# Who splits the shared expert's weights: from GpSimd's multiply and subtract to VectorE's copy and subtract, ahead of the first self-attention scores

## The chip, the cores and the metric

The kernel runs on one NeuronCore of a Trainium2 chip. The metric is the device time of one execution in microseconds (us), lower is better. A core has five engines that run their own instruction streams and meet only through semaphores: TensorE (PE in the profile; PEld is its weight load), VectorE (DVE), ScalarE (ACT), GpSimd (POOL) and SyncE (SP), which here only issues DMAs.

## The reference

One Perceiver-style block over `x` of shape (8, 128, 512):

```python
x = x + cross_attention(layernorm(x), ctx_1024, Wq, Wk, Wv, Wo, bo)   # 8 heads of 64, context 8 x 2048 x 512
x = x + self_attention(layernorm(x), wq, wk_down, wv_down, wk_up, wv_up, wo)  # causal, 8 heads, 2 kv groups, latent 32
xt = layernorm(x)                                                     # 1024 tokens
probs = softmax(xt @ Wg); topv, topi = top_k(probs, 2)                # 8 experts, F = 1024
moe = sum over the two chosen experts e of weight * (gelu(xt @ Wu[e]) @ Wd[e])
shared = gelu(xt @ W1) @ W2
return x + shared + moe
```

All is float32. Where a matmul is done in the faster `float32r` form, an operand is split into a high part (the value rounded to float32r) and a low part (the value minus the high part), and three products replace one: high by high, low by high, high by low.

## The kernel before

`perceiver_block` runs three parts one behind the other: `cross_attention` (to about 1032 us), `self_attention` (about 1032 to 1230 us) and `experts`. The change lies in `self_attention`. There each engine has an order written out by hand. The work goes by sequences `s` = 0 to 7 of 128 tokens.

The head of `self_attention`: for each `s`, PE does the cross-attention's output product `out{s}`, DVE adds it to `x2` and normalises it (`add`, `norm`), GpSimd takes the root (`rstd ** -0.5`, L1137), PE turns the result round (`xT{s}`). Then PE folds the weights: it turns the query weights (`wqT0` to `wqT7`), makes `keys(0)`, `queries(0)` and `scores(0)`. The first thing that DVE does behind `norm(7)` is `maxes(0)` (L1615, L1618), which waits for `scores(0)`. ScalarE follows with `exps(0)` and `normalise(0)`, and PE with `turn_probs(0)`.

The loop over `s` (L1426 for PE): `turn_probs(s)`, `scores(s+1)`, `mix(s)`, `self_out(s)`, then DVE's `add` and `norm` (L1606, with GpSimd's root L1175 between them), `turn_norm` of `x3T{s}` (L1193 on PE), ScalarE's copy of it, and `gate(s)`, the routing logits. From `s` = 1 on, PE also does the shared expert for one earlier sequence at a time: `up_high` needs all four high parts of the up-weights (`hi_done` of 4), `up_low` the low ones, and `down_high` and `down_low`, first at `s` = 2, all eight chunks (`hi_done` and `lo_done` of 8). In the same loop DVE does the routing of the sequence before (`choose`, L1745 to L1754: the two largest, a cast of their indices at L1747, and `both` at L1750), and PE's `rank(s-1)` (L1326) waits for `both`.

The shared expert's weights `W1` and `W2` come in eight chunks of 128 x 1024 float32 (512 KB). SP loads chunk `i` into a raw room, and it is split into `hu`/`hd` (high) and `lu`/`ld` (low). The raw rooms are reused: chunks 0, 4 and 7 share one, 2 and 5 another, 3 and 6 another, 1 has its own. Rooms of chunks 2, 3, 5 and 6 lie in the self-attention's query weights `wq`, so SP waits for PE to be done with them; the head of `kl`, that GpSimd clears at L1159 once PE is done with the same weights, lies in the other half of `wq`. SP's order:

```python
for i in range(CH):
    if i == 0:
        await_filled(sp, f"out{B - 1}")
    if i == 2:
        await_filled(sp, f"wqT{SH - 1}")
    if i >= 4:
        sp.wait_ge(lo_done, (1, 3, 4, 5)[i - 4])
    sp.dma_start(raw_part(i, False), weight_source(up_ap[0], down_ap[0], i)).then_inc(raw_in[i], 16)
```

Before the change GpSimd does the splits: the high part as a multiply by a column of ones (L1165), the low part as a subtract (L1168). It does chunks 0 to 5 in a row as soon as they are there, chunk 6 behind the root of `s` = 0, and chunk 7 behind that of `s` = 1.

Of the kernel before, what the change touches and what calls it, by code (L numbers as in the profile page):

```python
# [5 lines left out]
F32 = mybir.dt.float32  # L6
F32R = mybir.dt.float32r
U32 = mybir.dt.uint32
ALU = mybir.AluOpType
# [3 lines left out]
P = 128  # L13
# [8 lines left out]
E, F = 8, 1024  # L22
# [19 lines left out]
CH = 8  # L42
# [12 lines left out]
def weight_chunk(up, down, i):  # L55

    if i < DC:
        return up[:, i, :]
    return down[:, 2 * (i - DC):2 * (i - DC) + 2, :].rearrange("p f n -> p (f n)")
# [846 lines left out]


def self_attention(nc, x_ap, bo, wxo, wxo_in, wq_ap, wkd_ap, wvd_ap, wku_ap, wvu_ap, wo_ap, wg_ap, up_ap, down_ap,
                   o_dram, o_early, stage, on, x2, xn3, logits, hu, hd, lu, ld, rowT_h, rowT_l, gT_h, gT_l, raw_in, hi_done, lo_done, one,
                   x_late, x_early, pair_ps, rows_dram, routing, added):  # L910


# [4 lines left out]
    with ExitStack() as ctx:  # L917
# [3 lines left out]
        def sem(name):  # L921
            return ctx.enter_context(nc.semaphore(name))
# [46 lines left out]
        def raw_part(i, flat=True):  # L969

            if i in (2, 3, 5, 6):
                part = wq[:, 2 + (i in (3, 6)), :]
                return part if flat or i < DC else part.rearrange("p (f n) -> p f n", f=2)
            part = wxo[:, 2:4, :] if i == 1 else wxo[:, 0:2, :]
            return part.rearrange("p f n -> p (f n)") if flat or i < DC else part
# [114 lines left out]
        rowTh_done = sem("rowTh_done2")  # L1090
        rowTl_done = sem("rowTl_done2")
        gTh_done = sem("gTh_done2")
        one_set = sem("one_set")
        on_set = sem("on_set")

        block = ctx.enter_context(nc.Block())
# [23 lines left out]
        @block.gpsimd  # L1120
        def _(pool):
            pool.memset(mhalf[:, :], -0.5).then_inc(consts, 1)
            pool.memset(ident[:, :], 0.0).then_inc(consts, 1)
            pool.memset(mask[:, :], 0.0).then_inc(consts, 1)
            pool.memset(one[:, :], 1.0).then_inc(one_set, 1)
            pool.wait_ge(consts, 3)
            pool.affine_select(out=ident[:, :], in_=ident[:, :], compare_op=ALU.not_equal, fill=1.0, base=0,
                               pattern=[[-1, P]], channel_multiplier=1).then_inc(consts, 1)
            pool.affine_select(out=mask[:, :], in_=mask[:, :], compare_op=ALU.is_ge, fill=-(2.0 ** 100), base=0,
                               pattern=[[-1, P]], channel_multiplier=1).then_inc(consts, 1)  # L1130
            def add_bias(s):
                pool.wait_ge(x_got[s // HB], 16)
                nc.gpsimd.tensor_tensor(x2[s], x2[s], bo[:, 0:D], ALU.add).then_inc(xb_done, 1)

            for s in range(B):
                pool.wait_ge(var_done, s + 1)
                nc.gpsimd.tensor_tensor(rstd[:, s % 2, :], rstd[:, s % 2, :], mhalf[:, :], ALU.pow) \  # L1137
                    .then_inc(rstd_done, 1)
                if s + XE < B:
                    add_bias(s + XE)  # L1140

            pool.memset(routing.heap[:, 0, :], 0.0).then_inc(routing.heap_done, 1)
            pool.iota(routing.iota[:, :], pattern=[[1, E]], base=0, channel_multiplier=0,
                      allow_small_or_imprecise_dtypes=True).then_inc(on_set, 1)
            pool.iota(routing.base[:, :], pattern=[[REGION * P, E]], base=0, channel_multiplier=0,
                      allow_small_or_imprecise_dtypes=True).then_inc(on_set, 1)
            pool.iota(xn3[:, :, TOKEN], pattern=[[P, B]], base=0, channel_multiplier=1,
                      allow_small_or_imprecise_dtypes=True).then_inc(on_set, 1)
            await_filled(pool, f"out{B - 1}")
            pool.memset(eye, 0.0).then_inc(on_set, 1)  # L1150
            pool.memset(before, 0.0).then_inc(on_set, 1)
            pool.memset(ones, 1.0).then_inc(on_set, 1)
            pool.wait_ge(on_set, 6)
            pool.affine_select(out=eye, in_=eye, compare_op=ALU.not_equal, fill=1.0, base=0,
                               pattern=[[-1, P]], channel_multiplier=1).then_inc(on_set, 1)
            pool.affine_select(out=before, in_=before, compare_op=ALU.is_ge, fill=1.0, base=0,
                               pattern=[[-1, P]], channel_multiplier=1).then_inc(on_set, 1)
            await_filled(pool, f"wqT{SH - 1}")
            pool.memset(kl, 0.0).then_inc(kl_zero, 1)  # L1159
            pool.wait_ge(one_set, 1)  # L1160

            def split(i):

                pool.wait_ge(raw_in[i], 16)
                nc.gpsimd.tensor_tensor(weight_chunk(hu, hd, i), raw_part(i),  # L1165
                                        one[:, 0:1].broadcast_to([P, F]), ALU.mult).then_inc(hi_done, 1)
                pool.wait_ge(hi_done, i + 1)
                nc.gpsimd.tensor_tensor(weight_chunk(lu, ld, i), raw_part(i), weight_chunk(hu, hd, i),  # L1168
                                        ALU.subtract).then_inc(lo_done, 1)

            for i in range(CH - 2):
                split(i)
            for s in range(B):
                pool.wait_ge(var_done, s + (B + 1))
                nc.gpsimd.tensor_tensor(rstd[:, s % 2, :], rstd[:, s % 2, :], mhalf[:, :], ALU.pow).then_inc(rstd_done, 1)  # L1175
                if s < 2:
                    split(CH - 2 + s)
                if s:
                    routing.count(pool, s - 1)
                if 0 < s < B - 1:  # L1180
                    routing.scatter(pool, s - 1)
# [388 lines left out]
        def _(dve):  # L1570
# [31 lines left out]
            def norm(s, n):  # L1602

                par = s % 2
                dve.wait_ge(rstd_done, n + 1)
                nc.vector.tensor_scalar(xn3[:, s, 0:D], x2[s], mv[:, par, 0:1], rstd[:, par, :], ALU.subtract,  # L1606
                                        ALU.mult).then_inc(xn_done, 1)
# [13 lines left out]
            def invert(s):  # L1621
                par = s % 2
                for g in range(SKV):
                    await_copied(dve, f"sc{s}{g}")
                    nc.vector.reciprocal(inv[:, par, g, :], sums[:, par, g, :]).then_inc(inv_done, 1)

            def take_places(s):

                name = f"rk{s}"
                await_filled(dve, name)  # L1630
                copy(nc.vector.tensor_tensor(routing.place[:, :], bank(name)[:, 0:E], routing.base[:, :], ALU.add), name)
                await_copied(dve, name)
                routing.place_rows(dve, s)

            for s in range(B):
# [3 lines left out]
                if s:  # L1639
                    norm(s - 1, s - 1)  # L1640
            norm(B - 1, B - 1)
            dve.wait_ge(consts, 5)
            maxes(0)
            invert(0)
# [731 lines left out]
def perceiver_block(nc, x, ctx_t, xq, xk, xv, xo, xbo, sq, skd, svd, sku, svu, so, gate, up, down, out):  # L2376

    q_dram = nc.dram_tensor("q_scratch", (2, PAIRS, P, B * T), F32, kind="Internal").ap()
    o_dram = nc.dram_tensor("o_scratch", (B, P, PAIRS, T), F32, kind="Internal").ap()

    rows_dram = nc.dram_tensor("rows_scratch", (ROWS, P, WIDE), F32, kind="Internal").ap()
    with ExitStack() as ctx:
        wxo = ctx.enter_context(nc.sbuf_tensor("wxo", [P, PAIRS, D], F32))
        wxo_in = ctx.enter_context(nc.semaphore("wxo_in"))
        stage = ctx.enter_context(nc.sbuf_tensor("stage", [P, 2, 2, QT], F32))
        on = ctx.enter_context(nc.sbuf_tensor("on", [P, PAIRS, P], F32))
        o_early = ctx.enter_context(nc.semaphore("o_early"))
# [8 lines left out]
        x2 = [x_soon[:, s, :] if s < XE else x_late[:, s - XE, :] for s in range(B)]  # L2396
        xn3 = ctx.enter_context(nc.sbuf_tensor("xn3", [P, B, WIDE], F32))
        logits = ctx.enter_context(nc.sbuf_tensor("logits", [P, B, E], F32))

        hu = ctx.enter_context(nc.sbuf_tensor("hu0", [P, DC, F], F32R))  # L2400
        hd = ctx.enter_context(nc.sbuf_tensor("hd0", [P, F // P, D], F32R))
        lu = ctx.enter_context(nc.sbuf_tensor("lu0", [P, DC, F], F32R))
        ld = ctx.enter_context(nc.sbuf_tensor("ld0", [P, F // P, D], F32R))
        rowT_h = ctx.enter_context(nc.sbuf_tensor("rowT_h", [P, DC, P], F32R))
        rowT_l = ctx.enter_context(nc.sbuf_tensor("rowT_l", [P, DC, P], F32R))
        gT_h = ctx.enter_context(nc.sbuf_tensor("gT_h", [P, F // P, P], F32R))
        gT_l = ctx.enter_context(nc.sbuf_tensor("gT_l", [P, F // P, P], F32R))
        one = ctx.enter_context(nc.sbuf_tensor("one2", [P, 1], F32))
        added = ctx.enter_context(nc.semaphore("added"))
        routing = Routing(nc, ctx, logits, xn3, rows_dram, added)  # L2410
        raw_in = [ctx.enter_context(nc.semaphore(f"raw_in_w{i}")) for i in range(CH)]
        hi_done = ctx.enter_context(nc.semaphore("hi_done_w"))
        lo_done = ctx.enter_context(nc.semaphore("lo_done_w"))
        self_attention(nc, x, bo, wxo, wxo_in, sq, skd, svd, sku, svu, so, gate, up, down, o_dram,
                       o_early, stage, on, x2, xn3, logits, hu, hd, lu, ld, rowT_h, rowT_l, gT_h, gT_l, raw_in, hi_done, lo_done, one,
                       x_late, x_early, pair_ps, rows_dram, routing, added)
        experts(nc, wxo, stage, on, up, down, out, rows_dram, x2, xn3, logits, hu, hd, lu, ld,
                rowT_h, rowT_l, gT_h, gT_l, raw_in, hi_done, lo_done, routing, added, pair_ps, bo)
# [32 lines left out]
```

## Time and profile before

| | |
|---|---|
| median of 3 runs | 1518.37 us |
| the runs | 1518.37, 1518.51, 1514.19 us |
| the profiled execution's own time | 1513.15 us |
| its span (first to last instruction) | 1511.3 us |
| PE busy | 1473.2 us (97%) |
| PEld, DVE, ACT, POOL busy | 1210.0, 725.4, 712.5, 583.5 us |
| mean granted TensorE clock | 0.992 |

The span is what the views of the profile cover; the execution's own time is 1.85 us longer. A row of the timeline gives the start in us from the span's start, the busy time, the engine, the line of the kernel, what is written and read, how many instructions are merged in the row, and in brackets how long the engine sat idle before it and who released it. In rows of windows the column PEclk is the granted TensorE clock as a share of 2.4 GHz.

### The profile page before, as it was taken

The page shows a single profiled execution, that of the slowest core. Times are in us where ns is not written, and L with a number is a line of the kernel's source. Part 1 is how long each engine was busy: PE and PEld are TensorE (multiplying, and loading weights), DVE is VectorE, ACT ScalarE, POOL GpSimd, SP SyncE. Part 2 cuts the span into 40 slices and gives each one's busy share as a digit, 9 for nine tenths or more (in the row PEclk, how much of TensorE's full clock was granted, in tenths as well). Part 3 has the DMA queues.
Part 4 walks back from the last instruction along what each step waited for, and adds up shares of the span by engine and source line. Part 5 has one row for each costly group of instructions (what it writes and reads, how often), then busy time and mean ns, then how long its engine had stood idle before and what let it go on. Part 6 is the DMA issues. An engine that isn't in the chain of part 4 may idle for free. (4 is left out here: it accounts for less than half of the span.)

```text
span 1511.3 us, 25621 instructions
## 1 busy us (share of the span) xinstructions
PE 1473.2 (97%) x10086; PEld 1210.0 (80%) x10086; DVE 725.4 (48%) x1277; ACT 712.5 (47%) x1248; POOL 583.5 (39%) x523
## 2 busy tenths in 40 slices
PE   8999999999999999999999999999989989999997
PEld 6678888888888888888888888876557778888996
DVE  5124533731813633453363282287266655654575
ACT  3244534544544454454354464351466634544563
POOL 3112941752572491293185166135731121111112
PEclk9999999999999999999999999999999999999999
DMA  6111032014114104104102310405300027566564
GB/s 222 63 57 36 29 115 64 33 48 128 35 30 120 63 2 148 50 15 130 53 29 76 100 36 29 162 1 187 109 15 29 29 85 264 177 194 177 151 216 136
DMA packets 63014, 137.62 MB, mean 91 GB/s; under 512 B 8320, under 2 KB 12480, under 8 KB 62912
## 3 DMA queue, kind: packets, MB, share of 16 engines
q1 hardware_dynamic: 53216, 119.04, 24.1%
q0 software_dynamic: 5168, 8.44, 2.7%
q10 hardware_dynamic: 4528, 8.71, 1.7%
q8 instruction: 72, 1.18, 0.3%
q14 instruction: 30, 0.25, 0.1%
HBM read 99.47 MB, written 39.31 MB: 92 GB/s over the span
## 5 line engine op out<-in xcount | busy, mean ns | idle before, releaser
L308 POOL TENSOR_TENSOR ctx_l<-stage,ctx_h 128x1024 fp32r<-128x1024 f32 x62 | 147.4, 2398 | 481.5 <-ACT ctx_h L694 481.5
L375 PE MATMUL pair_ps<-ctx_h,wk 128*128 128x512 f32 x1024 | 331.4, 395 | 0.0
L375 PE MATMUL pair_ps<-wv,ctx_h 128*128 128x512 f32 x992 | 312.4, 396 | 1.0 <-POOL ctx_l L308 1.0
L802 DVE TENSOR_TENSOR s_top<-ps_s,s_top 128x512 f32<-128x512 f32 x192 | 121.2, 684 | 339.2 <-ACT s L663 339.2
L375 PEld LDWEIGHTS pair_ps<-ctx_h,wk 128*128 128x128 f32 x1024 | 192.4, 188 | 42.5 <-issue 1.2
L375 PEld LDWEIGHTS pair_ps<-wv,ctx_h 128*128 128x128 f32 x992 | 181.5, 188 | 42.8 <-POOL ctx_l L308 1.4
L645 ACT ACTIVATE vt<-pair_ps 128x512 f32<-128x512 f32 x126 | 75.2, 598 | 267.4 <-PE pair_ps L375 206.2
L375 PE MATMUL pair_ps<-ctx_l,wk 128*128 128x512 f32 x512 | 199.7, 390 | 0.0
L375 PE MATMUL pair_ps<-wv,ctx_l 128*128 128x512 f32 x496 | 193.8, 391 | 0.0
L663 ACT ACTIVATE s<-ps_s 128x512 f32<-128x512 f32 x256 | 132.9, 603 | 60.7 <-PE ps_s L439 36.7
L638 ACT ACTIVATE kT<-pair_ps 128x512 f32<-128x512 f32 x128 | 76.6, 598 | 177.2 <-PE pair_ps L375 177.2
L439 PEld LDWEIGHTS ps_s<-qT,kT 64*128 64x128 f32 x2048 | 119.3, 188 | 19.2 <-issue 16.5
L439 PE MATMUL ps_s<-qT,kT 64*128 64x128 f32 x2048 | 131.6, 279 | 0.0
L670 ACT ACTIVATE s<-s 128x1024 f32<-128x1024 f32 x128 | 125.8, 1049 | 4.6 <-DVE s L832 4.6
L804 DVE COPY s_top<-ps_s 128x512 f32<-128x512 f32 x64 | 40.4, 685 | 174.6 <-ACT s L663 174.6
L468 PEld LDWEIGHTS ps_o<-s,vt 128*64 128x64 f32 x2048 | 111.6, 137 | 3.7 <-issue 2.9
L468 PE MATMUL ps_o<-s,vt 128*64 128x128 f32 x2048 | 113.9, 273 | 0.0
L375 PEld LDWEIGHTS pair_ps<-ctx_l,wk 128*128 128x128 f32 x512 | 96.3, 188 | 19.7 <-issue 1.2
L375 PEld LDWEIGHTS pair_ps<-wv,ctx_l 128*128 128x128 f32 x496 | 93.2, 188 | 19.9
L832 DVE TENSOR_TENSOR s<-s,ps_s 128x2048 f32<-128x2048 f32 x48 | 106.1, 2275 | 0.0
L1985 POOL TENSOR_TENSOR bo<-bo 128x1 f32 x24 | 6.2, 257 | 195.8 <-DVE xn L2314 195.8
L339 POOL TENSOR_TENSOR wxo<-s 128x512 f32<-128x512 f32 x56 | 71.9, 1284 | 10.1 <-ACT s L670 5.0
(368 smaller groups left out, 2359.7 us busy)
## 6 DMA issues: line engine op xcount, KB each, us to landing
stage<-in_ctx_dram SPq DMA_DIRECT2D x63, 512.0 KB, 4.1
rows_scratch<-bo SPq DMA_DIRECT2D x83, 258.5 KB, 4.8
raw_u<-in_up_dram SPq DMA_DIRECT2D x36, 512.0 KB, 5.3
stage<-in_down_dram SPq DMA_DIRECT2D x18, 512.0 KB, 4.4
raw_e<-in_down_dram SPq DMA_DIRECT2D x18, 512.0 KB, 4.4
xn<-rows_scratch ACTq DMA_DIRECT2D x8, 517.0 KB, 5.2
xn<-rows_scratch ACTq DMA_DIRECT2D x8, 258.5 KB, 5.7
s<-in_x_dram SPq DMA_DIRECT2D x2, 1024.0 KB, 10.5
```

The lines of the kernel that those rows point to most:

```text
L308: nc.gpsimd.tensor_tensor(lo, raw, hi, ALU.subtract).then_inc(done, 1)
L339: link(nc.gpsimd.tensor_tensor(room, parts[0], parts[1], ALU.add))
L375: mm = nc.tensor.matmul(out, w(c), m(c), start=(c + k == 0), stop=(c == DC - 1 and k == 2))
L439: mm = nc.tensor.matmul(ps_e[:, 2 * (n % 2) + e, i], kT[rows, p, i * P:(i + 1) * P], qT[rows, p, :], start=True, stop=True)
L468: mm = nc.tensor.matmul(ps_o[e * XD:(e + 1) * XD, p, :], vt[:, (b * MT + t) % RING, h * XD:(h + 1) * XD], s[:, h, t, :], start=(t == 0), s ...
L638: nc.scalar.activation(kT[:, p, :], ps_p[:, NTH[b, "K", g, p] % 2], ACT.Copy).then_inc(k_copied, 1)
L645: nc.scalar.activation(vt[:, nth_v(b, g, t) % RING, :], made, ACT.Copy) \
L663: nc.scalar.activation(s[:, 2 * p + e, 4 * g:4 * g + 4, :], ps_e[:, 2 * (n % 2) + e], ACT.Copy) \
L670: nc.scalar.activation(part, part, ACT.Exp, scale=X_SCALE).then_inc(exp_done, 1)
L802: ins = nc.vector.tensor_tensor(top[:, p, e], bank, top[:, p, e], ALU.max)
L804: ins = nc.vector.tensor_copy(top[:, p, e], bank)
L832: nc.vector.tensor_tensor(s[:, h], s[:, h], largest_score, ALU.subtract).then_inc(shifted, 1)
```

## The change

GpSimd's splits are taken out, with the column of ones that the multiply needed (a tile, its memset and its semaphore). VectorE gets them: behind `norm(7)` and ahead of `maxes(0)` it splits all eight chunks in a row, the high part as a copy that rounds, the low part as the same subtract as before. SP's loads and their waits are unchanged, and so is whoever waits for `hi_done` and `lo_done`.

```diff
@@ block.gpsimd of self_attention
-            pool.memset(one[:, :], 1.0).then_inc(one_set, 1)
...
             pool.memset(kl, 0.0).then_inc(kl_zero, 1)
-            pool.wait_ge(one_set, 1)
-
-            def split(i):
-
-                pool.wait_ge(raw_in[i], 16)
-                nc.gpsimd.tensor_tensor(weight_chunk(hu, hd, i), raw_part(i),
-                                        one[:, 0:1].broadcast_to([P, F]), ALU.mult).then_inc(hi_done, 1)
-                pool.wait_ge(hi_done, i + 1)
-                nc.gpsimd.tensor_tensor(weight_chunk(lu, ld, i), raw_part(i), weight_chunk(hu, hd, i),
-                                        ALU.subtract).then_inc(lo_done, 1)
-
-            for i in range(CH - 2):
-                split(i)
+
             for s in range(B):
                 pool.wait_ge(var_done, s + (B + 1))
                 nc.gpsimd.tensor_tensor(rstd[:, s % 2, :], rstd[:, s % 2, :], mhalf[:, :], ALU.pow).then_inc(rstd_done, 1)
-                if s < 2:
-                    split(CH - 2 + s)
@@ block.vector of self_attention
+            def split(i):
+
+                dve.wait_ge(raw_in[i], 16)
+                nc.vector.tensor_copy(weight_chunk(hu, hd, i), raw_part(i)).then_inc(hi_done, 1)
+                dve.wait_ge(hi_done, i + 1)
+                nc.vector.tensor_tensor(weight_chunk(lu, ld, i), raw_part(i), weight_chunk(hu, hd, i),
+                                        ALU.subtract).then_inc(lo_done, 1)
...
             norm(B - 1, B - 1)
+            for i in range(CH):
+                split(i)
             dve.wait_ge(consts, 5)
             maxes(0)
```

## Rows read from the trace of the kernel before

**Rows 1.** The page: the span.

```profile
span 1511.3 us, 25621 instructions
```

**Rows 2.** Windows: busy time by engine, granted clock, DMA, in two stretches.

```profile
1056.00:1082.40 26.40, 24.82 (x144) 15.07 (x146) 2.71 (x8) 12.46 (x23) 20.32 (x19) 1.00 0.38 122
...
1161.00:1179.00 18.00, 18.00 (x109) 14.10 (x108) 11.27 (x50) 11.74 (x34) 2.76 (x4) 1.00 0.08 31
```

**Rows 3.** Timeline of GpSimd, 1055 to 1150 us: the memset of kl, and splits.

```profile
1064.12 1.80 POOL L1159 MEMSET wq<- 128x2048 f32 x1 [3.47 <-PE bank L1193]
...
1083.12 1.90 POOL L1165 TENSOR_TENSOR hd<-wxo,one 128x1024 fp32r<-128x1024 f32 x1
...
1101.61 1.89 POOL L1165 TENSOR_TENSOR hd<-wq,one 128x1024 fp32r<-128x1024 f32 x1
...
1117.14 1.89 POOL L1165 TENSOR_TENSOR hd<-wxo,one 128x1024 fp32r<-128x1024 f32 x1
1119.11 2.43 POOL L1168 TENSOR_TENSOR ld<-wxo,hd 128x1024 fp32r<-128x1024 f32 x1
```

**Rows 4.** Timeline of VectorE, 1055 to 1150 us.

```profile
1082.48 0.30 DVE L1615 CUSTOM_DVE_ANT_0 bank<-bank,mask 128x128 f32<-128x128 f32 x1 [22.97 <-PE bank L1290]
...
1083.62 1.44 DVE L1618 TENSOR_SCALAR nmx<-mx 128x4 f32<-128x4 f32 x1
...
1101.68 2.11 DVE L1606 TENSOR_SCALAR xn<-x_soon,mv,rstd 128x512 f32<-128x512 f32 x1 [0.66 <-POOL rstd L1175]
...
1117.21 2.11 DVE L1606 TENSOR_SCALAR xn<-x_soon,mv,rstd 128x512 f32<-128x512 f32 x1 [0.67 <-POOL rstd L1175]
...
1119.70 1.87 DVE L1747 CAST xn<-index 128x2 f32<-128x2 uint32 x1
...
1137.59 0.17 DVE L1747 CAST xn<-index 128x2 f32<-128x2 uint32 x1
```

**Rows 5.** Line L1606, 1095 to 1230 us: durations in ns, minimum, median, maximum.

```profile
L1606 DVE TENSOR_SCALAR xn<-x_late,mv,rstd x6: 546/548/549, 1135.6 to 1226.8; 128x512 f32<-128x512 f32 x6
```

**Rows 6.** Timeline of TensorE's matmuls, 1055 to 1150 us.

```profile
1090.84 1.33 PE L1193 MATMUL bank<-ident,stage 128*128 128x128 f32 x8
...
1103.93 0.63 PE L1193 MATMUL bank<-ident,xn 128*128 128x128 f32 x4 [1.35 <-DVE xn L1606]
1105.34 1.03 PE L1188 MATMUL pair_ps<-wg,wqlT 128*128 128x8 f32 x8 [0.78 <-ACT wqlT L1477]
1106.22 1.46 PE L1193 MATMUL bank<-ident,stage 128*128 128x128 f32 x8
1107.61 2.08 PE L1290 MATMUL bank<-wq,qlT 64*128 64x256 f32 x8
...
1119.47 0.63 PE L1193 MATMUL bank<-ident,xn 128*128 128x128 f32 x4 [1.12 <-DVE xn L1606]
1122.35 0.36 PE L1326 MATMUL pair_ps<-both,on 128*128 128x8 f32 x2 [2.26 <-DVE both L1750]
...
1123.68 1.84 PE L1193 MATMUL bank<-ident,stage 128*128 128x128 f32 x8
1125.45 2.00 PE L1290 MATMUL bank<-wq,qlT 64*128 64x256 f32 x8
...
1143.58 1.03 PE L1193 MATMUL bank<-ident,stage 128*128 128x128 f32 x8
1144.55 1.13 PE L1290 MATMUL bank<-wq,qlT 64*128 64x256 f32 x8
```

**Rows 7.** Windows of one us: the granted clock (1.00, 0.50) behind the idle stretches.

```profile
1107.00:1108.00 1.00, 1.00 (x6) 0.67 (x6) 0.28 (x1) 0.68 (x2) 0.00 (x0) 0.50 0.00 0
```

**Rows 8.** The tile lu: VectorE's subtracts in the experts' part.

```profile
L2304 DVE TENSOR_TENSOR lu<-raw_u,hu x36: 1217/1219/1228, 1260.8 to 1496.0; 128x1024 fp32r<-128x1024 f32 x36
```

**Rows 9.** The loads of L1115, all eight: issue to landing.

```profile
DMA to landing us min/median/max: 3.5/3.8/5.4
```

**Rows 10.** Timeline of ScalarE, 1055 to 1110 us: normalise(0).

```profile
1088.95 2.45 ACT L1504 ACTIVATE stage<-stage,inv 128x128 f32<-128x128 f32 x8
```

More of the change, by code:

```diff
@@ L908, in self_attention @@
 def self_attention(nc, x_ap, bo, wxo, wxo_in, wq_ap, wkd_ap, wvd_ap, wku_ap, wvu_ap, wo_ap, wg_ap, up_ap, down_ap,
-                   o_dram, o_early, stage, on, x2, xn3, logits, hu, hd, lu, ld, rowT_h, rowT_l, gT_h, gT_l, raw_in, hi_done, lo_done, one,
+                   o_dram, o_early, stage, on, x2, xn3, logits, hu, hd, lu, ld, rowT_h, rowT_l, gT_h, gT_l, raw_in, hi_done, lo_done,
                    x_late, x_early, pair_ps, rows_dram, routing, added):
@@ L1092, in self_attention @@
         gTh_done = sem("gTh_done2")
-        one_set = sem("one_set")
         on_set = sem("on_set")
@@ L2407, in perceiver_block @@
         gT_l = ctx.enter_context(nc.sbuf_tensor("gT_l", [P, F // P, P], F32R))
-        one = ctx.enter_context(nc.sbuf_tensor("one2", [P, 1], F32))
         added = ctx.enter_context(nc.semaphore("added"))
@@ L2414, in perceiver_block @@
         self_attention(nc, x, bo, wxo, wxo_in, sq, skd, svd, sku, svu, so, gate, up, down, o_dram,
-                       o_early, stage, on, x2, xn3, logits, hu, hd, lu, ld, rowT_h, rowT_l, gT_h, gT_l, raw_in, hi_done, lo_done, one,
+                       o_early, stage, on, x2, xn3, logits, hu, hd, lu, ld, rowT_h, rowT_l, gT_h, gT_l, raw_in, hi_done, lo_done,
                        x_late, x_early, pair_ps, rows_dram, routing, added)
```

## The prediction, as it was put on record

> **What bounds the kernel now.** I read the page first, then windows of the stage that the change touches, then the timelines of its engines. The span is 1511.3 us [rows 1], and TensorE is busy for 97% of it (time and profile before), so an edit on VectorE or GpSimd counts only where TensorE waits for it. In the loop over s its steady step is full: 18.00 us of matmuls in 18.00 us at clock 1.00 [rows 2]. The touched stretch is different. From 1056 to 1082 us GpSimd is busy for 20.3 of 26.4 us, and VectorE for 2.7 [rows 2]. VectorE sits idle for 22.97 us before its first maximum at 1082.48, which waits for TensorE's first scores [rows 4]. That is the hole into which the splits go.
>
> The second thing to see is in VectorE's durations. norm (L1606) takes 0.55 us in the last six sequences [rows 5] but 2.11 us for s = 0 and for s = 1 [rows 4]. The cast at L1747 takes 0.17 us at 1137.6 but 1.87 at 1119.7 [rows 4], and L1618, four elements per partition, takes 1.44 at 1083.62 [rows 4]. Each time a split of GpSimd is running: the norm of 1101.68 ends at 1103.79, and GpSimd's multiply of 1101.61 ends at 1103.50; the norm of 1117.21 ends at 1119.32, the multiply of 1117.14 at 1119.03; the cast ends at 1121.57, the subtract of 1119.11 at 1121.54; L1618 ends at 1085.06, the multiply of 1083.12 at 1085.02 [rows 3, 4]. So VectorE's instruction waits for the whole of GpSimd's, and ends 0.03 to 0.29 us behind it. The Trainium skill (SBUF — State Buffer, "SBUF: two separate sides") says the same as a rule: one pair of ports is shared by VectorE and GpSimd under an exclusive lock, held for the whole instruction, and the loser is blocked. The trace agrees (2.11 against 0.55 us).
>
> TensorE does wait for these: 1.35 us before the x3T transposes at 1103.93, 1.12 before those at 1119.47, both released by norm, and 2.26 before rank at 1122.35, released by both, which stands two instructions behind the cast [rows 6].
>
> **The change part by part.**
>
> *Work put on VectorE.* Eight copies and eight subtracts, 128x1024 each. The subtract has its own row: 1.22 us in the same form [rows 8]. The copy from SBUF to SBUF of this size isn't in the trace. From below: the norm, 512 elements, has 0.29 us left once GpSimd has let go, so 1024 elements cost 0.58. From above: the subtract's 1.22. I take 0.65, since the copy has one input like the norm. A split is then 1.87 us (1.80 to 2.44) and eight are 15.0 (14.4 to 19.5), against the 22.97 us hole. The Trainium skill (VectorE: DVE Perf Modes, "The perf-mode tier table") has a float32 copy between SBUF tiles at two elements per cycle; my estimate from its 1.23 us for 2048 is about 0.69 for 1024, and 15.3 us for the eight.
>
> *Do they end in time?* Chunks 0 and 1 are in when the hole opens or 1 us behind, and done by about 1064.2. Loads 2 and 3 go out when the last wqT is filled, the event that also releases GpSimd's memset at 1064.12 [rows 3]. With 3.8 us to landing [rows 9] chunk 2 is in at about 1068.0. From there six splits of 1.9 us take 11.4 us, to about 1079.4. The reuse waits fit: load 5 goes out when chunk 2 is done (1069.9) and lands at 1073.7, chunk 5's turn; load 7 goes out when chunk 4 is done (1073.7) and lands at 1077.5, chunk 7's turn. So maxes(0) is reached at 1079.4 to 1080, 2.5 to 3 us ahead of the scores at 1082.48. With the dear copy it is 1068.0 + 6 x 2.44 = 1082.7, and with all landings at 5.4 us [rows 9] 1082.5: late by 0.2 or nothing.
>
> *What a delay would cost.* What queues behind the splits on VectorE is maxes(0), then invert, the wol copies and the pT copy; exps(0), normalise(0) and turn_probs(0) hang on them. normalise(0) now runs from 1088.95 to 1091.40 [rows 10], and TensorE starts turn_probs(0) at 1090.84 straight from other work, with no idle before it [rows 6]. Without the two L1618 stalls ScalarE's chain is about 2 us earlier, so maxes(0) may be 2 us late before TensorE notices. Cost of the added work: 0.
>
> *The memset of kl.* A VectorE copy may hold GpSimd up as GpSimd held VectorE up. Here the lock rule of that page of the skill speaks against the change. GpSimd has only small things and this memset (1064.12 to 1065.92) in the hole [rows 3]. A collision delays it by one copy, 0.6 to 1.2 us, and ScalarE wants kl only behind keys(0), over 3 us later, as far as I read its order. Cost 0; if that cover were gone, at most 1.2.
>
> *What GpSimd gives back.* (a) L1618 twice, 1.44 instead of 0.17: turn_probs(0) takes 1.33 instead of 1.03 us [rows 6] because its second half waits for ScalarE. Gain 0.3. (b) norm(0) 1.56 us shorter: the idle of 1.35 goes; TensorE's own queue then ends just behind it. Gain 1.35. (c) norm(1) 1.56 and the cast 1.70 us shorter, 3.26 on the chain to both: the idles of 1.12 and 2.26, together 3.38, go but for what is late next. That is the gate, which waits for ScalarE's copy of x3T, 0.78 behind the transposes at s = 0 [rows 6]; rank's four short matmuls cover some 0.45 of it, so 0.3 comes back. Gain 3.05. Sum of (a) to (c): 4.7 us.
>
> *The clock.* (d) Behind each of the two idle stretches the granted clock falls to 0.50 (1.2 of 2.4 GHz) for about three us [rows 7]. At the low level turn_probs and scores take 1.46 and 2.08 us at 1106.22, and 1.84 and 2.00 at 1123.68; at full clock they take 1.03 and 1.13 [rows 6]. The differences are 1.38 and 1.68, together 3.06. With less idle ahead of them I expect the clock to stay at 1.00. Then mix, rowT_l and maxes on VectorE and ScalarE's gelu are late next, and I give 0.45 and 0.35 back to them. Gain 2.25, with 0 and 3.06 as ends.
>
> *No cost:* the memset of the column of ones and its wait, gone from GpSimd's queue, lay beside TensorE's work. SP's loads 4 to 7 go out earlier, into a stretch with no other loads (DMA share 0.38 over it [rows 2]).
>
> Sum: 4.7 + 2.25 = 6.95, say 6.9 us. The profiled execution (span 1511.3, time 1513.15) would become 1504.4 and 1506.2. The median of the runs shown, 1518.37, lies 5.2 above that execution's time; from it the same step gives 1511.5. Later parts start from tile 7's routing and TensorE's order, and shift as a whole.
>
> **The rivals.**
>
> *The idle goes, the clock doesn't follow.* 0.78 us of idle at 1105 stays [rows 6], and low clock stretches may move rather than vanish. For it: they are the part that I can't see in advance. Against it: a step without idle runs at 1.00 throughout [rows 2]. Gain 4.7, median 1513.7.
>
> *The stalls were cover.* Taking VectorE's stalls away shows ScalarE as late next (exps and gelu of the loop), or the saved time is waited away in the experts' part. For it: ScalarE is busy for 11.7 of 18 us in a steady step [rows 2]. Against it: TensorE is full in that step, so nobody makes it wait. Gain 0 to 3, say 1.5; median 1516.9.
>
> *The splits hold the first scores up (the other side).* Place: maxes(0). The split chain ends after 1082.48 by more than the 2 us of slack; each us then is a us on TensorE. It takes the whole gain back when the splits end 2 + 6.9 us late, at about 1091.4, which needs (1091.4 - 1068) / 6 = 3.9 us for a split, more than three times the subtract's row. At 5 us a split: end at 1098, 13.5 us late, 6.6 net loss, median about 1523 to 1525. For it only that no rounding copy of this size is in the trace; against it every row of VectorE at 1024 elements.
>
> **How the numbers follow.** Stalls and clock both gone 0.55; stalls only 0.22; cover 0.17; splits too late 0.06. 0.3%, about 4.5 us, is about what a measurement of this kernel can tell from no change, and its own three runs lie 4.3 us apart. The likeliest case clears that by 2.4 us, the second by nothing: of the first I count some 0.48 as faster, of the second half (0.11), of the third little (0.02). So faster 0.61, within 0.32, slower 0.07. Predicted: 1511.5. Range: below, the full clock gain with nothing given back (3.06 instead of 2.25) and the run-to-run spread of 4.3, 1506.0; above, the cover case at 1516.9 and a little, 1517.5. Beyond lie the slower case and the tails, under 2 in 10.
>
> **What would show it.** In the new profile: VectorE's copies at 0.6 to 0.7 us and subtracts at 1.22, between about 1060 and 1080; an idle of 2 to 3 us before the first L1615; L1618, L1606 and L1747 at 0.17, 0.55 and 0.17 us everywhere behind it; no wait of L1193 on norm at s = 0 and 1, and none of L1326; the gate waits by some 0.3 at s = 1; PEclk 1.00 from 1100 to 1130; the start of experts some 7 us earlier. I am wrong if copies take over 1.3 us, if the first maximum isn't released by TensorE, if TensorE waits anew for ScalarE in s = 1 or 2, or if the low clock is still there.

## The result and the profile after

The changed kernel takes 1504.92 us (median of 6 runs, 1504.27 to 1506.52), the kernel before 1515.42 (6 runs, 1511.69 to 1518.51). The ratio is 0.9934, 95% interval 0.9922 to 0.9945: faster by 10.0 us on 1515 (8.3 to 11.8). The forecast was faster, 6.9 us, at 1511.5 in a range of 1506.0 to 1517.5; the time lies 1.1 us below that range. The profiled execution took 1504.98 us:

```profile
span 1503.1 us, 25619 instructions
```

VectorE's timeline of the changed kernel (lines are shifted: the split is L1614 and L1616, maxes L1599 and L1602, norm L1590, the cast L1741) answers to [rows 4, 5, 8, 9]:

```profile
1059.89 0.70 DVE L1614 CAST hu<-wxo 128x1024 fp32r<-128x1024 f32 x1 [0.29 <-DMA wxo<-in_up_dram]
1060.62 1.22 DVE L1616 TENSOR_TENSOR lu<-wxo,hu 128x1024 fp32r<-128x1024 f32 x1
...
1067.66 0.69 DVE L1614 CAST hu<-wq 128x1024 fp32r<-128x1024 f32 x1 [3.86 <-DMA wq<-in_up_dram]
...
1075.66 0.70 DVE L1614 CAST hd<-wq 128x1024 fp32r<-128x1024 f32 x1 [0.34 <-DMA wq<-in_down_dram]
...
1078.25 1.22 DVE L1616 TENSOR_TENSOR ld<-wxo,hd 128x1024 fp32r<-128x1024 f32 x1
1082.13 0.30 DVE L1599 CUSTOM_DVE_ANT_0 bank<-bank,mask 128x128 f32<-128x128 f32 x1 [2.65 <-PE bank L1274]
...
1083.27 0.17 DVE L1602 TENSOR_SCALAR nmx<-mx 128x4 f32<-128x4 f32 x1
...
1101.42 0.55 DVE L1590 TENSOR_SCALAR xn<-x_soon,mv,rstd 128x512 f32<-128x512 f32 x1 [0.67 <-POOL rstd L1161]
...
1114.25 0.55 DVE L1590 TENSOR_SCALAR xn<-x_soon,mv,rstd 128x512 f32<-128x512 f32 x1 [0.66 <-POOL rstd L1161]
...
1115.18 0.17 DVE L1741 CAST xn<-index 128x2 f32<-128x2 uint32 x1
```

The copy takes 0.70 us and the subtract 1.22, the splits end at 1079.47, and VectorE still idles 2.65 us until TensorE's scores: the bracket names TensorE, not the splits. The stalls of [rows 4] are gone: 1.44 became 0.17, 2.11 became 0.55 twice, 1.87 became 0.17.

TensorE's timeline answers to [rows 6]:

```profile
1090.85 1.05 PE L1177 MATMUL bank<-ident,stage 128*128 128x128 f32 x8
...
1102.15 0.60 PE L1177 MATMUL bank<-ident,xn 128*128 128x128 f32 x4
1103.58 1.03 PE L1172 MATMUL pair_ps<-wg,wqlT 128*128 128x8 f32 x8 [0.83 <-ACT wqlT L1461]
1104.47 1.07 PE L1177 MATMUL bank<-ident,stage 128*128 128x128 f32 x8
1105.47 1.13 PE L1274 MATMUL bank<-wq,qlT 64*128 64x256 f32 x8
...
1109.76 1.96 PE L1172 MATMUL pair_ps<-wol,o_mid 128*128 128x512 f32 x4 [0.54 <-DVE o_mid L1572]
...
1116.14 0.36 PE L1310 MATMUL pair_ps<-both,on 128*128 128x8 f32 x2 [0.34 <-DVE both L1744]
...
1117.47 1.07 PE L1177 MATMUL bank<-ident,stage 128*128 128x128 f32 x8
1118.47 1.13 PE L1274 MATMUL bank<-wq,qlT 64*128 64x256 f32 x8
...
1121.56 2.09 PE L1356 MATMUL pair_ps<-hd,gT_h 128*128 128x512 f32 x8 [0.36 <-ACT gT_h L1529]
...
1136.13 1.03 PE L1177 MATMUL bank<-ident,stage 128*128 128x128 f32 x8
```

The idles of 1.35, 1.12 and 2.26 us are gone or 0.34, and small ones of 0.54 and 0.36 have come. turn_probs and scores run at full speed. ScalarE's normalise(0) of [rows 10] starts 2.7 us earlier than before, so turn_probs(0) no longer overlaps it:

```profile
1086.22 2.46 ACT L1488 ACTIVATE stage<-stage,inv 128x128 f32<-128x128 f32 x8
```

The starts of turn_probs(0) to (3) mark the steps, and windows between them show the clock; first the changed kernel (13.62, 13.00 and 18.66 us, clock 1.00):

```profile
1090.85:1104.47 13.62, 12.79 (x67) 6.95 (x66) 6.08 (x29) 10.24 (x33) 0.55 (x1) 1.00 0.00 0
1104.47:1117.47 13.00, 12.12 (x79) 8.87 (x78) 9.15 (x45) 7.62 (x28) 0.75 (x2) 1.00 0.00 1
1117.47:1136.13 18.66, 18.30 (x110) 14.31 (x110) 12.00 (x55) 12.49 (x36) 3.67 (x5) 1.00 0.08 30
```

and the kernel before, in the execution of [rows 1 to 10]:

```profile
1090.84:1106.22 15.38, 13.16 (x66) 6.91 (x66) 7.64 (x29) 11.27 (x36) 5.78 (x4) 1.00 0.00 1
1106.22:1123.68 17.46, 13.91 (x78) 9.72 (x78) 12.50 (x45) 8.97 (x30) 5.05 (x4) 0.90 0.00 1
1123.68:1143.58 19.90, 19.90 (x110) 15.44 (x110) 12.00 (x55) 11.37 (x33) 3.66 (x5) 0.91 0.07 28
```

Between turn_probs(0) and (3) lie 52.74 us before and 45.28 after: 7.5 of the 8.2 us between the two spans.

### The profile page after: what moved, and what is told of

Its sections match the earlier page's. It is cut to its first block and busy times, and to the rows that moved or that the text cites. A ratio compares the mean times of both kernels' runs of the same rounds, so it can differ in the third digit from the quotient of the medians.

```text
span 1503.1 us, 25619 instructions
## 1 busy us (share of the span) xinstructions
PE 1467.7 (98%) x10086; PEld 1207.1 (80%) x10086; DVE 733.1 (49%) x1293; ACT 712.6 (47%) x1248; POOL 550.8 (37%) x506
## 6 DMA issues: line engine op xcount, KB each, us to landing
s<-in_x_dram SPq DMA_DIRECT2D x2, 1024.0 KB, 10.5
```

## The experiments

Sixteen runs, in four groups. "Lost" and "gained" compare medians unless a ratio is named; the interval of a ratio is about 2 us to either side or less. A step goes from the start of turn_probs(s) to that of turn_probs(s+1), and the stage is the three steps from turn_probs(0) to turn_probs(3).

### Both kernels again

> The kernel before once more, for its own trace and the noise of the comparison. Two theories of why the medians lie 10.0 to 10.5 us apart where the two traces show 7.5 us in the stage touched and 8.2 in the span. Stage theory: the extra 2 to 3 us is made in the same stage, since the length of the low-clock stretches behind the two idle stretches differs from execution to execution of the kernel before; then this trace shows the stretch from the end of the head (turn_probs(0), 1090.8) to turn_probs(3) at another length than 52.7 us, by as much as its total differs from 1511.3. Elsewhere theory: the spread is made in the cross-attention or the experts' part, and the stage is 52.7 us again within 0.5. Ratio expected: 1.000 plus or minus 0.002.

> The changed kernel once more. Ratio 0.993 to 0.995 against before (8 to 10 us). Stage theory: its stretch from turn_probs(0) to turn_probs(3) is 45.3 us again within 0.3, and its runs lie within 2 to 3 us of each other.

> The kernel before, for one more trace. Stage theory of the spread: the total goes with the length of the low-clock stretches behind the idle stretches at s = 0 and s = 1, each of them none, 3.4 or 6.8 us long and worth up to 1.7 us per 3.4; an execution above 1514.5 us shows two stretches, one of them long. The stretch from turn_probs(0) to turn_probs(3) is 52.7 us at 6.8 us of low clock in all.

> As the one before it: the total against the low-clock stretches of this execution.

> As the one before it: the total against the low-clock stretches of this execution.

> The changed kernel again, beside e15: 1505, stretch from turn_probs(0) to turn_probs(3) 45.3 us, no low clock between 1090 and 1130.

> One more trace of the changed kernel: its parts before 1090 and behind turn_probs(3) against those of the kernel before, to see whether the gain that the touched stage does not hold (10 us less 8.3) lies there. If so, the part behind turn_probs(3) is 366 to 367.3 us against a mean of 367.5 in five traces of before.

The kernel before against itself: ratio 1.000 (0.9991 to 1.0009). The changed one: 1504.98 at 0.9937 (0.9924 to 0.9951), and 1504.93 at 0.9945 (0.9923 to 0.9966), there with one of six executions at 1513.79, at a mean granted clock of 0.944 where the others have 0.993 to 0.995, and the others below 1505.3. All traces, in us from their windows and timelines:

| kernel, trace | span | to turn_probs(0) | steps s = 0, 1, 2 | stage | behind it |
|---|---|---|---|---|---|
| before, first | 1511.3 | 1090.84 | 15.38, 17.46, 19.90 | 52.74 | 367.72 |
| before, e1 | 1510.8 | 1091.40 | 15.43, 17.47, 20.27 | 53.17 | 366.23 |
| before, e10 | 1511.4 | 1090.99 | 15.36, 17.67, 19.80 | 52.83 | 367.58 |
| before, e11 | 1512.3 | 1090.61 | 15.42, 18.29, 20.91 | 54.62 | 367.07 |
| before, e12 | 1514.5 | 1090.94 | 15.43, 18.24, 20.93 | 54.60 | 368.96 |
| after, first | 1503.1 | 1090.85 | 13.62, 13.00, 18.66 | 45.28 | 366.97 |
| after, e2 | 1503.8 | 1091.29 | 13.61, 13.00, 18.67 | 45.28 | 367.23 |
| after, e14 | 1503.4 | 1091.01 | 13.61, 13.01, 18.63 | 45.25 | 367.14 |
| after, e16 | 1502.7 | 1091.02 | 13.62, 13.00, 18.64 | 45.26 | 366.42 |

The stage of the changed kernel repeats within 0.03 us. That of the kernel before differs by 1.9, and where it is long, the clock is lower. The slowest trace (e12):

```profile
1106.37:1124.61 18.24, 14.45 (x78) 10.32 (x78) 12.84 (x47) 8.97 (x30) 5.05 (x4) 0.88 0.00 1
1124.61:1145.54 20.93, 20.93 (x110) 16.24 (x110) 11.86 (x53) 11.48 (x33) 3.66 (x5) 0.86 0.07 26
```

In windows of one us the clock is at 0.50 for about 3.4 us in each of two places in the first trace; in e12 for 3.4 behind the first idle stretch and 6.8 behind the second; in e1 not at all behind the first and 6.8 behind the second; in the changed kernel nowhere between 1090 and 1130, in all four traces.

The trace e1 shows something more. TensorE's idle stretches at s = 0 are the same as in the first trace (1.35 and 0.78 us), and yet the clock stayed at 1.00 behind them, so the same idle time does not always bring the low clock:

```profile
1106.83 1.07 PE L1193 MATMUL bank<-ident,stage 128*128 128x128 f32 x8
...
1118.88 0.63 PE L1193 MATMUL bank<-ident,xn 128*128 128x128 f32 x4 [1.14 <-DVE xn L1606]
```

That gives the price of each low stretch within one and the same kernel. The last row is e13, a run of a later section, in which the second low stretch is absent:

| trace | low clock behind the first, the second idle stretch | from turn_probs(1) to the x3T transposes of s = 1 | from there to turn_probs(3) |
|---|---|---|---|
| before, first | 3.4, 3.4 | 13.25 | 24.11 |
| before, e1 | none, 6.8 | 12.05 | 25.69 |
| before, e10 | 3.4, 3.4 | 13.34 | 24.13 |
| before, e11 | 3.4, 6.8 | 13.53 | 25.67 |
| before, e12 | 3.4, 6.8 | 13.54 | 25.63 |
| e13 | 3.4, none | 13.12 | 22.40 |

The first stretch costs 1.2 to 1.5 us against e1. The second costs 1.7 us where it is 3.4 long and 3.2 to 3.3 where it is 6.8 long, against e13. Together that is 2.9 us in the first trace, 3.3 in e1, 3.0 in e10 and 4.7 to 4.8 in e11 and e12, 3.7 in the mean. Not in these prices is the wait of 0.36 us for gT_h, which the changed kernel has in that step and e13 has not.

Means of the traces: span 1512.06 against 1503.25, 8.8 us apart, of which 8.3 (53.59 less 45.27) in the stage and 0.6 behind it. So of the difference between the two kernels nearly all is made in the stage. The spread of the kernel before is not: e1 has the shortest span and a stage 0.4 us longer than the first trace's, and e12's span has 1.4 us more behind the stage than the mean, beside 1.0 more in it. The stage theory holds for the low clock's part in the stage, the "elsewhere" theory for about half of the spread of the spans.

### Which part of the edit gains

> VectorE splits chunks 0 to 5 ahead of the first scores, chunks 6 and 7 stay on GpSimd behind the roots of s = 0 and 1. Theory of the stalls (VectorE waits for GpSimd's whole split, and TensorE for VectorE): only the two L1618 stalls go, 0.3 us on TensorE; the norms at s = 0 and 1 still take 2.1 us, the cast 1.9, and both low-clock stretches are there; gain 0.3, at most 1 us. Rival, the gain comes from the quicker split work that leaves GpSimd's queue in the hole: six of eight chunks moved, so 6 to 7 of the 8 to 10 us.

Written as an edit of the changed kernel (GpSimd keeps the column of ones and the split of before):

```diff
-            for i in range(CH):      # VectorE, ahead of maxes(0)
+            for i in range(CH - 2):
                 split(i)
...
+                if s < 2:            # GpSimd, behind the roots, as before
+                    split(CH - 2 + s)
```

Measured: 1513.69 us, ratio 0.9994 (0.9985 to 1.0003). Six of eight splits moved, and nothing gained that can be told from noise. VectorE in this kernel (norm L1604, cast L1755):

```profile
1101.38 2.11 DVE L1604 TENSOR_SCALAR xn<-x_soon,mv,rstd 128x512 f32<-128x512 f32 x1 [0.74 <-POOL rstd L1173]
...
1116.56 2.11 DVE L1604 TENSOR_SCALAR xn<-x_soon,mv,rstd 128x512 f32<-128x512 f32 x1 [0.66 <-POOL rstd L1173]
...
1119.05 1.85 DVE L1755 CAST xn<-index 128x2 f32<-128x2 uint32 x1
```

L1616, its maxes, is at 0.17 us, the rest stalls as before. The rival (6 to 7 us) has fallen.

> GpSimd does all eight splits in a row ahead of the loop, none behind the roots; VectorE gets nothing. Chunks 6 and 7 then run from about 1091.7 to 1100.3, beside maxes(1) and self_out(0), and the root of s = 0 is wanted at 1101.1. Theory of the stalls: the norms at s = 0 and 1 and the cast are at 0.55 and 0.17 us, so (b), (c) and the clock part (d) of the prediction come without VectorE doing any split; L1618 of s = 0 and of s = 1 stall by about 1.3 to 2 us each, in front of ScalarE's exps, which costs up to 2 us: gain 5 to 7.5 us, 70% or more of the change's own. Rival, that VectorE's quicker splitting itself is the gain: none or under 1 us.

```diff
-            for i in range(CH - 2):  # GpSimd, kernel before
+            for i in range(CH):
                 split(i)
...
-                if s < 2:
-                    split(CH - 2 + s)
```

Measured: 1507.96 us, ratio 0.9962 (0.9948 to 0.9976), a gain of 5.8 us with no split on VectorE: in the range that I gave, but 60% of the change's 9.5 in the same comparison where I had said 70% or more. Its steps are 15.66, 13.80 and 18.63 us. Most of what it doesn't gain, 2.0 us, lies at s = 0, where the two last splits now stand beside maxes(1), on VectorE and then on TensorE:

```profile
1093.55 1.70 DVE L1616 TENSOR_SCALAR nmx<-mx 128x4 f32<-128x4 f32 x1
...
1096.29 0.82 DVE L1616 TENSOR_SCALAR nmx<-mx 128x4 f32<-128x4 f32 x1
```

```profile
1097.57 1.96 PE L1186 MATMUL pair_ps<-wol,o_mid 128*128 128x512 f32 x4 [0.99 <-DVE o_mid L1586]
...
1104.74 1.03 PE L1186 MATMUL pair_ps<-wg,wqlT 128*128 128x8 f32 x8 [1.34 <-ACT wqlT L1475]
```

The other 0.8 us lies at s = 1. Behind that idle of 1.34 us the clock is at 0.50 for 3.4 us, and the stretch has a clock of 0.88:

```profile
1105.63:1119.43 13.80, 13.48 (x79) 9.81 (x78) 9.24 (x46) 7.62 (x28) 0.76 (x2) 0.88 0.01 1
```

### VectorE held up without GpSimd

> The changed kernel with VectorE held for about 1.6 us ahead of norm(0) by two reductions into a scratch column (no result depends on them); GpSimd does no split. Theory of the stalls: what counts is that VectorE is late, not what GpSimd does, so TensorE idles about 1.3 us before the x3T transposes of s = 0, the clock falls behind it, and turn_probs(1) and scores(2) take 1.4 to 1.5 and 2.0 us again: 1.8 to 2.7 us of the gain lost, 1506.7 to 1508. Rival, GpSimd's splits cost TensorE something else as well (reads of the same memory): the hold costs its 1.35 us of idle at most, the clock stays up, about 1506.

> The changed kernel with VectorE held for 1.6 us ahead of norm(1) and for 1.8 us ahead of choose(0). Theory of the stalls: idles of about 1.1 and 2.2 us come back at s = 1, and the clock falls behind them: turn_probs(2) and scores(3) take 1.8 and 2.0 us instead of 1.07 and 1.13. Lost: 3.05 + 1.3 in the stage, 4.3 to 5 us. If the spread of the executions of the kernel before (1511.8 to 1517.0) is made by this low-clock stretch, these runs spread by 4 us or more too and the median loses 6 to 7; if not, they spread by 2 to 2.5 us like the changed kernel's.

```diff
+            def spend(*widths):      # results go to a scratch column
+                for n in widths:
+                    link(nc.vector.tensor_reduce(hold[:, :], raw_part(CH - 1)[:, 0:n], AX_X, ALU.max))
...
+                if s == 0:           # e5; in e6 s == 1, and spend(1024, 320) behind norm too
+                    spend(1024, 192)
                 norm(s, B + s)
```

e5: 1506.12 us, 1.1 more than the changed kernel's 1504.98 of another comparison (forecast 1.8 to 2.7; by the median it is the rival's 1506). Its ratio against the kernel before is 0.9951 (0.9937 to 0.9964) where the changed kernel's was 0.9937, and by that 2.1 us are lost; the times don't tell the theory from the rival. Its trace does, and shows the theory's mechanism: an idle of 0.68 (the hold lay partly under the wait for the root), the clock at 0.50 from 1106.3 to 1109.8, and 1.8 us more in the stage (14.44, 13.97, 18.67):

```profile
1103.29 0.63 PE L1177 MATMUL bank<-ident,xn 128*128 128x128 f32 x4 [0.68 <-DVE xn L1590]
1104.69 1.03 PE L1172 MATMUL pair_ps<-wg,wqlT 128*128 128x8 f32 x8 [0.78 <-ACT wqlT L1461]
1105.58 1.24 PE L1177 MATMUL bank<-ident,stage 128*128 128x128 f32 x8
1106.75 2.08 PE L1274 MATMUL bank<-wq,qlT 64*128 64x256 f32 x8
```

e6: 1509.36 us (1507.41 to 1510.59), 4.4 lost (forecast 4.3 to 5), with steps of 13.61, 16.88 and 20.08 us, 5.3 more in the stage than the changed kernel, and the low clock back:

```profile
1104.76:1121.64 16.88, 13.55 (x78) 10.01 (x78) 12.67 (x51) 8.97 (x30) 0.75 (x2) 0.91 0.01 1
1121.64:1141.72 20.08, 20.08 (x109) 15.53 (x110) 11.76 (x53) 11.37 (x33) 3.67 (x5) 0.90 0.07 27
```

GpSimd is busy for 0.75 us in the first of these windows. So a late VectorE is enough to bring back both the idle stretches and the low clock. Together the two holds bring back 7.1 of the 8.3 us of the stage (the idles that they make, 0.68, 0.47 and 2.34, are somewhat shorter than the 1.35, 1.12 and 2.26 of before), and 5.5 us by the medians. That leaves little room in the stage for another cost of GpSimd's splits; none was looked for in the rest of the kernel. The six executions of e6 spread over 3.2 us, between the 2 to 2.5 and the 4 that were to tell what makes the spread of the kernel before, so they don't tell.

> The changed kernel with four more VectorE passes over 1024 elements (about 1.25 us each) between the splits and maxes(0). The splits ended at 1079.5, the first scores are there at 1082.1; so maxes(0) starts at about 1084.5, 2.4 us late. The prediction's slack of 2 us: TensorE loses 0.3 to 0.5 us at turn_probs(0). Rival, no slack, VectorE being on the chain at once: 2.4 us lost.

> The same with eight more passes: maxes(0) at about 1089.5, 7.4 us late. Theory: 7.4 less the slack of 2 is 5.4 us of idle before turn_probs(0), and the clock falls behind it for some us more, so 5.4 to 8 us lost, 1510 to 1513, most of the gain gone. If the slack is larger, the loss is less one for one.

```diff
                 split(i)
+            spend(*[1024] * 4)       # e7; 8 in e8
             dve.wait_ge(consts, 5)
             maxes(0)
```

e7: 1505.33 us, 0.35 lost (1.1 by the ratio, 0.9944) with maxes(0) at 1084.24, and turn_probs(0) starts at 1090.36 without a wait: the slack covers it, and the rival with 2.4 us has fallen. e8: 1511.99, 7.0 lost, with maxes(0) at 1090.64; TensorE idles 4.82 us before turn_probs(0), and the clock is at 0.50 from 1092.9 to 1099.7, which makes these 8 transposes 2.24 us long instead of 1.05:

```profile
1096.18 2.24 PE L1177 MATMUL bank<-ident,stage 128*128 128x128 f32 x8 [4.82 <-ACT stage L1488]
```

maxes(0) was 8.2 us late here (1090.64 less 1082.13, and the first scores are 0.35 us later in this execution), so the slack behind the first scores is 3.3 us where I had put 2; the 2.65 us that VectorE idles before them come on top.

### The clock alone, and a version that beats both

> The kernel before with its splits on GpSimd and all of VectorE's stalls, but TensorE's two idle stretches filled with transposes of the identity into the banks that it is about to fill anyway (10 before x3T of s = 0, 8 before that of s = 1, 16 before rank; their results are written over). This takes away the low clock alone, not the idle time's own cost. Theory: the granted clock stays at 1.00 from 1100 to 1130, the stretch from turn_probs(0) to turn_probs(3) is 50.0 to 50.5 us instead of 52.7 to 54.6, and the median is 2.5 to 4 us below before's: the clock's share of the 10 us, which the prediction put at 2.25. If the clock falls all the same or the fill delays real work, the gain is under 1 us.

```diff
+            def keep_busy(name, n):
+                for _ in range(n):
+                    nc.tensor.transpose(bank(name)[:, 0:P], ident[:, :], ident[:, :])
...
                 await_empty(pe, name)              # turn_norm
+                if name in ("x3T0", "x3T1"):
+                    keep_busy(name, 10 if name == "x3T0" else 8)
...
                     pe.wait_ge(on_set, 8)          # rank, s == 0
+                    keep_busy(f"rk{s}", 16)
```

Measured: 1510.97 us (1510.09 to 1511.42), ratio 0.9973 (0.9963 to 0.9983): 4.1 us gained by the ratio and 4.4 by the medians, both above the 2.5 to 4 that I named, by transposes that compute nothing, with GpSimd's splits and VectorE's stalls all in place. The runs' spread is 1.3 us where the kernel before has 5.4 in the same comparison. The low clock is gone behind the second idle stretch, and not behind the first:

```profile
1090.28:1105.66 15.38, 14.29 (x76) 8.06 (x76) 7.63 (x29) 11.34 (x37) 5.83 (x4) 1.00 0.00 1
1105.66:1122.95 17.29, 16.59 (x102) 12.37 (x102) 12.53 (x45) 8.98 (x30) 5.08 (x4) 0.90 0.00 1
1122.95:1141.18 18.23, 18.23 (x110) 14.32 (x110) 11.99 (x55) 11.27 (x33) 3.66 (x5) 1.00 0.08 30
```

So the second low stretch costs the step s = 2 2.1 us on average (20.36 less 18.23). In the trace 3.1 us are gained (span 1509.0 against 1512.06). The expectation of 1.00 throughout failed at s = 0; the stage of 50.90 us lies just above the 50.0 to 50.5 that I named.

> The changed kernel, and the lesson carried to the cross-attention. There VectorE's diagonal (L824, identity times the row's maximum, 64 times) takes 0.27 us alone but up to 2.44 beside GpSimd's additions and subtracts, and TensorE waits 4.8 us in all for it at L455. The same values are made by one operation with its first operand in PSUM: the larger of a transposed score and the row's maximum (which is the maximum), times the identity. Theory that a VectorE operation with one operand in PSUM and one in SBUF isn't held up by GpSimd: all 64 at 0.25 to 0.35 us, the 4.8 us of idle mostly gone, 1500 to 1502. Rival: it is held up as before, no change from 1505.

> The changed kernel with the diagonal from PSUM again, on one chip with the changed kernel: 4 to 5 us below it, intervals against before apart.

```diff
-                    ins = nc.vector.tensor_scalar(diag[:, p % 2, e, :], ident[:, :], mcol[:, 2 * p + e:2 * p + e + 1], None,
-                                                  ALU.mult)
+                    ins = nc.vector.scalar_tensor_tensor(out=diag[:, p % 2, e, :], in0=max_room(p)[:, e * T:(e + 1) * T],
+                                                         scalar=mcol[:, 2 * p + e:2 * p + e + 1], in1=ident[:, :],
+                                                         op0=ALU.max, op1=ALU.mult)
```

The line L824 in the changed kernel (minimum, median, maximum in ns), then with the diagonal from PSUM:

```profile
L824 DVE TENSOR_SCALAR diag<-ident,mcol x64: 273/286/2437, 139.3 to 1006.9; 128x128 fp32r<-128x128 f32 x64
```

```profile
L824 DVE SCALAR_TENSOR_TENSOR diag<-ps_s,mcol,ident x48: 340/347/352, 150.2 to 1002.1; 128x128 fp32r<-128x128 f32 x48
...
L824 DVE SCALAR_TENSOR_TENSOR diag<-ps_m,mcol,ident x16: 343/347/351, 139.5 to 989.3; 128x128 fp32r<-128x128 f32 x16
```

Each is 0.06 us dearer than the median of before, and none stalls. Measured: 1500.39 us at 0.9906 (0.9889 to 0.9923), and beside e14 on one chip 1500.38 at 0.9904 (0.9890 to 0.9919) against 1504.93: 4.5 us under the changed kernel, 15 under the one before. turn_probs(0) starts at 1086.20 instead of 1091.04, so all of it is made in the cross-attention. TensorE's waits for the diagonal fell only from 4.8 to 2.0 us; that is 2.8 us of the 4.8, and where the other 2 come from is open. The edit changes two things at once, the operation (from tensor_scalar to scalar_tensor_tensor) and the place of its first operand (from SBUF to PSUM); no run takes them apart.

## Why the prediction was right and wrong

**What bounds it, and the lock.** Right. e3 and e4 show that the gain hangs on the two late splits, e5 and e6 that VectorE's lateness is the means.

**Cost on VectorE.** Right: copy 0.70 (0.65 taken, 0.58 to 1.22 as bounds), subtract 1.22, end of the splits at 1079.5 (1079.4 to 1080), nothing lost. The slack for a delay was put at 2 us and is about 3.3 (e8): normalise(0) starts 2.7 us earlier, not 2. It wasn't drawn on.

**The memset of kl.** Right in cost, 0, for want of a collision: it ran from 1064.20 to 1066.00, while VectorE idled from 1063.8 to 1067.66. Whether a split would have held it up is not shown. A collision took place elsewhere (last section).

**(a) to (c), 4.7 us.** As good as right. Step s = 0 is 1.8 us shorter in the mean (15.40 to 13.62) where (a) and (b) had 1.65. At s = 1 the gate waits for nothing and rank for 0.34, where I had the gate wait by 0.3: another instruction, the same size.

**(d), the clock, 2.25 us with 0 and 3.06 as ends: the step that failed, too small.** I read the low clock's cost from one execution and took its lengths as given. The five traces of the kernel before have a stage of 53.59 us in the mean, 0.85 more than that one, and up to 54.62. With (a) to (c) at 4.7, (d) was 8.3 - 4.7 = 3.6 us in the mean of the traces, outside my ends; in the traced pair of the prediction it was 2.8. The prices of the low stretches, read apart from the rest in the table of the five traces, say the same: less the 0.36 us of new waiting, 3.4 us in the mean and 2.5 in the first trace. So in the execution that it was read from, the term was little off. What it lacked is the other executions: the second low stretch is 6.8 us long in three of five, and costs 3.2 to 3.3 us there instead of 1.7. What it gave back was sized well (0.54 and 0.36 us of new waits; the 0.54 stands in e1 too, where the clock is full). e13 removes one of the two stretches and gains 4.1 us by the ratio, 2.7 in the stage (50.90 against the mean of 53.59).

**The base.** The second step that failed: 6.95 was taken from 1518.37, a median of three. In four later comparisons (7 to 21 executions each) the kernel before is at 1513.8 to 1515.4, and at 1515.4 in the result above. Of the 6.6 us between 1511.5 and 1504.9, 3.0 are this base (1518.4 less 1515.4), and 3.6 the gain. The lower end of the range has a slip besides: 1511.5 less the 0.8 of full clock gain and the 4.3 of spread is 1506.4, not 1506.0. The profiled execution's own time less 6.95, 1506.2, would have been 1.3 from the result, though that execution was a quick one.

**What is left.** Traces in the mean are 8.8 us apart, medians 10.0 to 10.5 (9.5 and 10.0 by the ratios of e2 and of the result). The traced executions of the kernel before average 1513.9 us of own time; its 69 later ones without a trace average 1514.6. Each has its mean granted clock on record: the 39 at 0.990 or below average 1515.4 us, the 22 at 0.992 or above 1513.3. So the slower ones are in the main those with more low clock. Where in the kernel they have it, no trace shows; that it is the stage fits with e13's small spread, and is argued. Why two of the first three executions took 1518.4 us stays open: no later one did.

**The rivals.** "The clock doesn't follow": it did, and is at 1.00 throughout the stage in four traces. "The stalls were cover": 0.54, 0.34 and 0.36 us of waits, no more. The last of them, at s = 2, is a wait for ScalarE's gT_h, which I had named as a sign of being wrong; it costs what (d) had given back for it. "Splits too late": e7 and e8 show that it takes over 3 us of lateness behind 1082 to start, and that 8 us give back 7.

## What to carry to other kernels

When VectorE's copies and tensor-scalar operations show durations far above their own minimum, look at what GpSimd runs at that moment: a long GpSimd instruction is paid for by whoever waits for VectorE, so put it where VectorE has nothing urgent, move it, or try a form of the VectorE operation that reads an operand from PSUM. An idle stretch of TensorE costs more than its length when the granted clock falls behind it; read that cost from several executions, and take base and gain from the same ones.

## What the hardware showed unasked

The lock works the other way too. While VectorE's first copies ran, GpSimd's affine_select of 128x128, 0.29 us in the kernel before, took 0.54 and 1.30:

```profile
1060.19 0.54 POOL L1152 TENSOR_SCALAR_AFFINE_SELECT on<-on 128x128 f32<-128x128 f32 x1
1060.69 1.30 POOL L1154 TENSOR_SCALAR_AFFINE_SELECT on<-on 128x128 f32<-128x128 f32 x1
```

It ends at 1061.99, and VectorE's copy of 1059.89 and subtract of 1060.62, which has both operands in SBUF, end at 1061.84; so it waited for the subtract as well. The Trainium skill (SBUF — State Buffer, "Who interferes with whom") names this: a VectorE instruction with two SBUF inputs contends with a GpSimd one that reads SBUF. The memset of kl kept its 1.80 us, but no VectorE instruction ran beside it.

In e13 the first idle stretch was filled with ten transposes (1.25 us of busy time, 0.17 and 0.78 of idle left) and the clock fell all the same at 1106; in the changed kernel 0.83 us of idle at the same place, without the fill, left it at 1.00. At s = 1 the same kind of fill, 24 transposes, kept the clock at 1.00. And in e1 the clock stayed at 1.00 at s = 0 with both idles in place. What decides it, no run here shows.
